# Cross-attention with routed experts: context transposed two steps ahead, quantised rows transposed by DMA

## The edit

The transposed context gets a second pair of tiles and its four turns move from the step before use to two steps before; the turns are counted from a list `PREPARE` that runs ahead of the loop. The transposes of the quantised rows of x and o are issued by SyncE as DMA transposes from one SBUF tile to the other, and the pieces xqT and oqT leave the lists of TensorE and ScalarE. All lists of order are new. The diff, cut:

```diff
     ORDER = {
-        "tensor": ("ctx0 o ctx1 S0 ctx2 xnT ctx3 logits v1 T0 S1 pos T1 v0 T2 k3 T3 S2 PV0 T4 k2 T5 k0 T6 oqT S3 T7 "
-                   "xqT wp T8 v2 T9 PV1 q T10 k1 T11 PV2 qT PV3").split(),
-        "vector": ("o_sums ctx0 o ctx1 M0 ctx2 ctx3 M1 logits LN r_sum r_probs r_top r_id r_expert ln_mv r_chosen "
-                   "r_mask o_top p_pick o_scale M2 p_slot M3 o_inv k3 x_norm M4 x_top p_valid p_row x_scale p_drop1 "
-                   "x_inv p_drop2 M5 k2 M6 k0 M7 wp x1 p_drop3 x1_stats p_int x1_mv h q xn p_next k1 qT").split(),
-        "scalar": ("ctx0 ctx1 ctx2 xnT ctx3 E0 logits E1 T0 T1 v1 E2 E3 v0 T2 k3 T3 T4 E4 k2 T5 E5 PV0 T6 oqT k0 T7 "
-                   "xqT E6 T8 E7 v2 T9 PV1 rms T10 k1 T11 PV2 qT PV3").split(),
-        "gpsimd": ("o o_int x_res ln_mv x_int x1_mv base q rms scatter").split(),
+        "tensor": ("S0 ctx0 xnT v1 o T0 ctx1 S1 ctx2 T1 logits T2 v0 T3 PV0 S2 pos T4 k0 T5 k3 T6 ctx3 S3 wp T7 k2 T8 "
+                   "PV1 q T9 v2 T10 PV2 qT T11 k1 PV3").split(),
+        "vector": ("o_sums M0 M1 ctx0 LN o M2 ln_mv ctx1 logits M3 r_sum r_probs r_top r_id r_expert o_top x_norm "
+                   "o_scale r_chosen o_inv r_mask x_top ctx2 M4 p_pick p_slot M5 p_valid k0 x_scale x_inv k3 M6 wp M7 "
+                   "ctx3 p_row x1 x1_stats k2 x1_mv q p_drop1 h qT p_drop2 p_drop3 xn p_int p_next k1").split(),
+        "scalar": ("ctx0 xnT E0 E1 v1 T0 ctx1 T1 E2 logits T2 E3 ctx2 T3 PV0 v0 T4 E4 k0 E5 T5 k3 ctx3 T6 E6 T7 E7 T8 "
+                   "k2 T9 PV1 rms T10 v2 PV2 T11 qT k1 PV3").split(),
+        "gpsimd": ("o ln_mv o_int x_int x_res x1_mv q base rms scatter").split(),
     }
+    PREPARE = ("ctx0@0 ctx1@0 ctx2@0 ctx3@0 v1@0 v0@0 k0@0 k3@0 k2@0 v2@0 q@0 ctx0@1 ctx1@1 k1@0 ctx2@1 qT@0 ctx3@1").split()
...
-    SHIFT = {"prep": 1, "attend": 0, "tail": -1, "route": -2}
+    SHIFT = {"ctx": 2, "prep": 1, "attend": 0, "tail": -1, "route": -2}
...
-    ctxT = [sb(f"ctxT{i}", [P, DC, MP], F32R) for i in range(2)]
+    ctxT = [None, [sb(f"ctxT1{i}", [P, DC, MP], F32R) for i in range(2)]]
...
+    ctxT[0] = [sb(f"ctxT0{i}", [P, DC, MP], F32R) for i in range(2)]
...
         def store(name, b):
             rows = bass.ds(b * N, N)
-            if name == "xres":
+            if name == "xqT":
+                settled(sp, xq_ready, b + 1)
+                settled(sp, prep_full, turn("q", b - 1)[2])
+                sp.dma_start_transpose(xqT[:, :, :], xq[:, :]).then_inc(xqT_ready, 16)
+            elif name == "oqT":
+                settled(sp, oq_ready, b + 1)
+                settled(sp, tail_full, tail_count("wp", b - 1))
+                sp.dma_start_transpose(oqT[:, :, :], oq[:, :]).then_inc(oqT_ready, 16)
+            elif name == "xres":
...
-        with sp.Fori(1, B - 3) as i:
-            load(i + 3)
-            for name, b in (("xres", i + 1), ("xnT", i - 1), ("rt", i - 1), ("base", i), ("xn", i)):
-                store(name, b)
...
+        with sp.Fori(1, 28) as i:
+            store("xnT", i - 1)
+            load_x(i + 3)
+            store("oqT", i)
+            load_ctx(i + 4)
+            store("xqT", i + 2)
+            store("xres", i + 1)
+            store("base", i)
+            store("xn", i)
+            store("rt", i - 1)
...
             elif name == "x_int":
-                settled(pool, prep_full, turn("xqT", b - 1)[2])
+                settled(pool, xqT_ready, b * 16)
...
             elif name == "o_int":
+                settled(pool, oqT_ready, b * 16)
...
-            elif name == "xqT":
-                bank, _, full = turn("xqT", b)
-                act.wait_ge(prep_full, full)
-                act.activation(xqT[:, :, :].rearrange("p c n -> p (c n)"), prep_ps[bank][:, 0:DC * N // 2].bitcast(BF16),
-                               ACT.Copy).then_inc(prep_done[bank], 1)
...
-            elif name == "xqT":
-                pe.wait_ge(xq_ready, b + 1)
-                out = ps[:, 0:DC * N // 2].bitcast(BF16)
-                for c in range(DC):
-                    last = nc.tensor.transpose(out[:, c * N:(c + 1) * N], xq[:, c * P:(c + 1) * P], identb[0:N, 0:N])
-                last.then_inc(prep_full, 1)
             elif name == "q":
-                pe.wait_ge(prep_done[turn("xqT", b)[0]], turn("xqT", b)[1] + 1)
+                pe.wait_ge(xqT_ready, b * 16 + 16)
...
-            elif name == "oqT":
-                pe.wait_ge(oq_ready, b + 1)
-                out = tail_ps[:, 0:DC * N // 2].bitcast(BF16)
-                for c in range(DC):
-                    last = nc.tensor.transpose(out[:, c * N:(c + 1) * N], oq[:, c * P:(c + 1) * P], identb[0:N, 0:N])
-                last.then_inc(tail_full, 1)
             elif name == "wp":
-                pe.wait_ge(oqT_ready, b + 1)
+                pe.wait_ge(oqT_ready, b * 16 + 16)
```

More of the change, by code:

```diff
@@ L294 @@
-        "gpsimd": ("x_res@30 o@30 o_int@30 x1_mv@30 base@30 rms@30 o@31 x_res@31 o_int@31 scatter@29 x1_mv@31 base@31 "
+        "sync": ("hx hgate hgu1 xnT@29 oqT@30 hd1 hgu2 xres@31 base@30 rt@29 hd2 xn@30 w0 xnT@30 oqT@31 hgu3 base@31 "
+                 "rt@30 hd3 xn@31 xnT@31 hgu4 rt@31 hd4 hgu5 slots0 hd5 hbase slots1 w1 hstore").split(),
[3 rows of a table added]
+                   "D7 U8 G9 D8 U9 G10 D9 U10 prep0 D10").split(),
[9 rows of a table added]
+                   "Wd5 H7 H8 H9 H10 R0 R1 Y0 Y1 Y2 Y3").split(),
[3 rows of a table added]
+                   "L4 logits@31 Wg4 Wu4 L5 Wd4 L6 Wg5 Wu5 Wd5 L7 L8 L9 L10 R0 R1").split(),
@@ L295 @@
+        "gpsimd": ("x_res@30 o@30 o_int@30 x1_mv@30 base@30 rms@30 x_res@31 scatter@29 o@31 o_int@31 x1_mv@31 base@31 "
                    "rms@31 scatter@30 scatter@31 gather0 gather1").split(),
     }
-    PREP_TURNS = {"xqT", "q", "qT"} | {f"ctx{i}" for i in range(DC)} | {f"k{i}" for i in range(NG)} | {f"v{i}" for i in range(KM)}
+    PREP_TURNS = {"q", "qT"} | {f"ctx{i}" for i in range(DC)} | {f"k{i}" for i in range(NG)} | {f"v{i}" for i in range(KM)}
     PREP = PREP_TURNS | {"LN", "ln_mv", "x_norm", "x_top", "x_scale", "x_inv", "x_int"}
@@ L299 @@
     ATTEND = {f"{n}{i}" for n, count in (("S", NG), ("M", H // 2), ("E", H // 2), ("T", NG * KM), ("PV", NG)) for i in range(count)}
-    TAIL_TURNS, ROUTE_TURNS = ["o", "oqT", "wp"], ["xnT", "logits", "pos"]
+    TAIL_TURNS, ROUTE_TURNS = ["o", "wp"], ["xnT", "logits", "pos"]
     ROUTE = set(ROUTE_TURNS) | {"r_sum", "r_probs", "r_top", "r_id", "r_expert", "r_chosen", "r_mask", "p_pick", "p_slot", "p_valid",
                                 "p_row", "p_drop1", "p_drop2", "p_drop3", "p_int", "p_next", "scatter"}
-    SHIFT = {"prep": 1, "attend": 0, "tail": -1, "route": -2}
+    SHIFT = {"ctx": 2, "prep": 1, "attend": 0, "tail": -1, "route": -2}
@@ L318, in attention @@
     x_in, ctx_in = sb("x_in", [N, D]), sb("ctx_in", [KP, KM, D])
-    ctxT = [sb(f"ctxT{i}", [P, DC, MP], F32R) for i in range(2)]
+    ctxT = [None, [sb(f"ctxT1{i}", [P, DC, MP], F32R) for i in range(2)]]
     xh, xq, q = sb("xh", [N, D]), sb("xq", [N, D], BF16), sb("q", [N, D])
     xqT = sb("xqT", [P, DC, N], BF16)
+    sb = Zone(nc, c.after_common, MAP_TOP[1])
+    ctxT[0] = [sb(f"ctxT0{i}", [P, DC, MP], F32R) for i in range(2)]
     sb = Zone(nc, *MAP_K[0])
@@ L390, in attention @@
     o_top_ready, o_quant, o_rounded = sem("o_top_ready"), sem("o_quant"), sem("o_rounded")
-    rstd_step, rstd_ready, xq_ready, q_ready = sem("rstd_step"), sem("rstd_ready"), sem("xq_ready"), sem("q_ready")
+    rstd_step, rstd_ready, xq_ready, xqT_ready, q_ready = (
+        sem(n) for n in ("rstd_step", "rstd_ready", "xq_ready", "xqT_ready", "q_ready"))
     prep_full, prep_hi = sem("prep_full"), sem("prep_hi")
@@ L413, in kind @@
     def kind(name):
-        return "prep" if name in PREP else "attend" if name in ATTEND else "route" if name in ROUTE else "tail"
+        return "ctx" if name[:3] == "ctx" else "prep" if name in PREP else "attend" if name in ATTEND else "route" if name in ROUTE else "tail"
     def steps(eng, order, stage, loop_entered=None, after_step0=None):
@@ L423, in step @@
                     stage(name, s + shift, (k + shift) % 2)
-        step(0, 0, ("prep", "attend"))
+        step(0, 0, ("ctx", "prep", "attend"))
         if after_step0:
             after_step0()
-        step(1, 1, ("prep", "attend", "tail"))
-        step(2, 0, ("prep", "attend", "tail", "route"))
+        step(1, 1, ("ctx", "prep", "attend", "tail"))
+        step(2, 0, ("ctx", "prep", "attend", "tail", "route"))
         with eng.Fori(0, (B - 4) // 2) as i:
@@ L432, in steps @@
             for k in range(2):
-                step(i * 2 + (3 + k), 1 - k, ("prep", "attend", "tail", "route"))
+                step(i * 2 + (3 + k), 1 - k, ("ctx", "prep", "attend", "tail", "route"))
         if loop_entered:
@@ L444, in final @@
                 others(name)
+    TURNS_IN_ALL = len(Attention.PREPARE) + (B - 1) * NT
     def half_of(u):
         return slice((1 - u // DC) * D, (2 - u // DC) * D)
-    def turn(name, b):
-        u = TURNS.index(name)
```

(207 more changed lines are left out.)

9 lines of the change are left out of this document (removed), and 30 rows, old and new, of the table FINAL.

## The computation

```python
def qdq(x):                       # rows to integers of -127..127 and a scale
    s = max(max(abs(x), -1) / 127, 1e-8)
    return clip(round(x / s), -127, 127) * s

xl = layernorm(x)
q = qdq(xl) @ qdq(wq).T + bq
k, v = split(ctx @ wkv.T + bkv)
o = softmax(q k^T / sqrt(32)) v          # 16 heads
x1 = x + qdq(o) @ qdq(wp).T + bp
h = layernorm(x1)
n = w_norm * h * rsqrt(mean(h * h) + 1e-6)
probs, sel = top_k(softmax(n @ w_router), 4)
out = x1 + h + sum over sel (probs * expert(n)) + sigmoid(n @ w_shared_gate) * shared_expert(n)
```

## The kernel as it stood

| what | value |
|---|---|
| median of 3 runs | 2304.71 us |
| the profiled execution, its own time | 2297.92 us |
| its span in the trace | 2296.2 us |
| TensorE busy (PE) | 2226.0 us, 97% |
| VectorE busy (DVE) | 1353.6 us, 59% |
| ScalarE busy (ACT) | 1126.0 us, 49% |
| GpSimd busy (POOL) | 742.1 us, 32% |
| chain that ended last | PE 94%, DVE 2%, DMA 2%, ACT 1% |
| attention loop, 80 to 1140 us: PE busy | 1037.49 us of 1060, granted clock 1.00 |
| final attention stretch, 1140 to 1320 us: PE busy | 165.67 us of 180, granted clock 0.91 |

### Its profile

How to read it: one execution, slowest core, us unless ns; L and a number is a source line. 1 busy time by engine, 2 the same in 40 slices (tenths; PEclk the granted TensorE clock), 3 DMA queues, 4 the chain that set the end, 5 groups by cost and what they waited for, 6 DMA issues and landing times.

```text
span 2296.2 us, 48199 instructions
## 1 busy us (share of the span) xinstructions
PE 2226.0 (97%) x16408; PEld 1888.1 (82%) x16408; DVE 1353.6 (59%) x2901; ACT 1126.0 (49%) x2684; POOL 742.1 (32%) x837
## 2 busy tenths in 40 slices
PE   6899999999999999999989999999998999999999
PEld 4788888888888888888867899999997888888887
DVE  4456666666666666665657476667666643443433
ACT  2566676666667666666664255555553110110100
POOL 1134434444444344444424133223322411211110
PEclk9899999999999999999979999999999999999999
DMA  4011211211212112112144577677767532322121
GB/s 128 23 58 46 63 51 50 67 47 53 61 44 62 51 50 67 48 53 63 38 122 122 167 246 244 224 236 249 242 222 240 167 105 73 92 73 92 55 73 37
DMA packets 167642, 241.35 MB, mean 105 GB/s; under 512 B 52416, under 2 KB 98496, under 8 KB 167584
## 3 DMA queue, kind: packets, MB, share of 16 engines
q1 hardware_dynamic: 149408, 194.36, 26.4%
q0 software_dynamic: 18176, 46.21, 6.9%
HBM read 193.11 MB, written 47.41 MB: 105 GB/s over the span
## 4 chain that ended last, share of the span: by engine, by line
PE 94%; DVE 2%; DMA 2%; ACT 1%; SPq 1%; issue 1%; POOL 0%; ACTq 0%; DVEq 0%; POOLq 0%
PE prep_ps L55 37%; PE s_ps L55 21%; PE pt_ps L1084 8%; PE pt_ps L55 8%; PE s_ps L1075 4%; PE tail_ps L1095 4%; PE tail_ps L55 2%; PE prep_ps L1034 2%; PE prep_ps L1059 1%; PE tail_ps L1122 1%; PE tail_ps L1112 1%; PE tail_ps L1101 1%; PE prep_ps L1064 1%; ACT xnT L975 1%; PE tail_ps L1350 1%
## 5 line engine op out<-in xcount | busy, mean ns | idle before, releaser
L55 PE MATMUL prep_ps<-wkvT,ctxT 128*125 128x512 f32 x1152 | 300.7, 411 | 4.2 <-DVE ctxT L668 3.8
L713 DVE TENSOR_REDUCE neg_max<-s_ps 112x2 f32<-112x750 f32 x256 | 237.7, 930 | 104.5 <-PE s_ps L1075 104.5
L55 PE MATMUL prep_ps<-ctxT,wkvT 128*128 128x376 f32 x1536 | 294.8, 341 | 1.3 <-DVE kT L698 1.3
L960 ACT ACTIVATE pT<-pt_ps 125x448 f32<-125x448 f32 x384 | 210.3, 548 | 163.2 <-PE pt_ps L1084 140.5
L953 ACT ACTIVATE probs<-s_ps,neg_max 112x375 f32<-112x375 f32 x512 | 289.3, 583 | 0.8 <-DVE neg_max L713 0.8
L55 PEld LDWEIGHTS prep_ps<-ctxT,wkvT 128*128 128x128 f32 x1536 | 258.7, 188 | 1.9 <-DVE kT L698 1.6
L55 PEld LDWEIGHTS prep_ps<-wkvT,ctxT 128*125 128x125 f32 x1152 | 212.2, 191 | 56.4 <-DVE ctxT L668 3.1
L1084 PEld LDWEIGHTS pt_ps<-ident,probs 112*125 112x125 f32 x1536 | 217.1, 192 | 43.3 <-issue 13.8
L1591 POOL DMA_INDIRECT picked<-expert_rows,rows x112 | 111.0, 991 | 433.6 <-DVE total L1703 360.1
L1084 PE MATMUL pt_ps<-ident,probs 112*125 112x112 f32 x1536 | 241.6, 280 | 4.8 <-ACT pT L960 4.6
L1335 POOL DMA_INDIRECT xg<-xn_rows,slots x64 | 126.9, 1983 | 304.1 <-DMA slots<-slot_tokens 274.0
(11 more groups left out here) (239 smaller groups left out, 4549.6 us busy)
## 6 DMA issues: line engine op xcount, KB each, us to landing
ctx_in<-in_ctx_dram SPq DMA_DIRECT2D x32, 750.0 KB
gate_in<-in_L_ffn_w_gate_dram SPq DMA_DIRECT2D x32, 704.0 KB, 4.7
up_in<-in_L_ffn_w_up_dram SPq DMA_DIRECT2D x32, 704.0 KB, 6.2
down_in<-in_L_ffn_w_down_dram SPq DMA_DIRECT2D x32, 512.0 KB, 7.1
expert_rows<-y SPq DMA_DIRECT2D x32, 512.0 KB, 2.7
x_in<-in_x_dram SPq DMA_DIRECT2D x32, 224.0 KB, 2.6
x_res<-in_x_dram SPq DMA_DIRECT2D x32, 224.0 KB, 2.7
base_rows<-base SPq DMA_DIRECT2D x32, 224.0 KB
```

Source lines behind the costliest of these rows:

```text
L55: done = nc.tensor.matmul(out, left[i], right[j], start=first and n == 0, stop=last and n == 2)
L713: dve.tensor_reduce(neg_max[:, 2 * p:2 * p + 2], s_ps[0:N, two, 0:M], axis=AX.X, op=ALU.max, negate=True).then_inc(max_ready, 1)
L960: act.activation(pT[u // KM % 2][:, u % KM, :], pt_ps[0:KP, 0:HG * N], ACT.Copy).then_inc(pt_done, 1)
```

## On the chip

The edit cost 6.8% of the run time.

| | before | after |
|---|---|---|
| median | 2303.32 us (4 runs) | 2458.37 us (4 runs, 2456.71 to 2461.19) |
| span of the profiled execution | 2296.2 us | 2455.0 us |

The ratio is 1.068, with a 95% interval of 1.0655 to 1.0706: the kernel is slower by 155 us.

What follows compares the result with a forecast made beforehand. TensorE was taken to set the pace, busy 1037.5 of 1060 us. About 12 us from removed transposes plus 14.0 us of logits' wait, less 2 us for a spare context, gave 24 us of gain: 2281 us, range 2262 to 2335.

Steps and rivals of the forecast that it cites:

- both suffice for an ordinary transfer: DMA transposes in the new order: oq's has some 9 us before wp's product, xq's about 6 us before q.
- strongest way to a slower kernel: xq's transpose queues behind the 750 KB context load on SyncE; q stalls 3 us in 29 steps, about 2368 us.
- The two transposes of TensorE: Transposes of xq and oq leave TensorE: 0.19 us each, about 12 us gained over 31 to 32 steps.
- The wait of the logits for ScalarE's copy: Router logits move further from the transpose of xn, so their wait, 14.0 us over 29 steps, should go.
- Start and final stretch: Before and after the loop: taken as even, since more orders change there than the forecast could price.

## Afterwards

### Why the forecast of a gain was wrong

**The main cause.** The change lets SyncE issue the next batch's context load, 750 KB, 0.7 us ahead of the DMA transpose of xq. The transpose then lands after 8.2 us (median) where it needs 2.3 us with the load behind it, and TensorE, which comes to q 4.4 us after the issue, waits 4.0 us in a step. Exchanging these two issues and nothing else took the kernel from 2458.4 to 2270.0 us: the 155 us of loss became a gain of 31 us against the kernel before, 2300.75 us beside it.

**The step that failed: "both suffice for an ordinary transfer".** The forecast counted about 6 us between the issue of xq's transpose and q, and took that as enough. The slack is 4.4 us (540.53 to 544.93 us in the trace), and behind the context load the transpose takes 8.2 us. The forecast had named this load as its strongest way to a slower kernel and gave all slower outcomes together a chance of one in four; the order of the two issues stood in the diff, and at 127 GB/s the load takes 6 us, so a slack of 6 us was no reason to expect no wait. For oq's transpose, which has no context load ahead of it, the same step held, though its slack is about 5 us and not the 9 counted: it lands after 2.4 us, and TensorE waited for it once, for 0.4 us.

**The mechanism named for that way was half right.** It said that the transpose queues behind the load in SyncE's queue. With the load (as many bytes, of another batch) issued by ScalarE on another queue at nearly the same moment, the transpose still took 8.1 us and the kernel 2454.0 us. With the load in the old place but cut by partitions, so that the DMA engines were busy to nine tenths instead of three, it took 4.6 us and the kernel 2287.1 us. So what they share is DMA engines, and not only a queue. The load of 125 partitions keeps about a third of the 16 busy for some 6 us. Of the 448 packets of 256 bytes in a transpose behind it, 308, eleven sixteenths, pass at once, and 140, five sixteenths, when the load is over; from the separate queue the same 140 pass among the load's packets, late too. The transpose is complete only with its last part. That the 140 are those of the very engines that carry the load is read from these counts, as the trace does not list packets by engine.

**The price of that way was mis-sized: 2368 us forecast, 2458 us measured.** The forecast had 29 waits of 3 us, 87 us; they were 4.0 us long, 116.7 us in all. It had nothing for the clock. Behind a wait of that length TensorE's granted clock was 0.50, the 1.2 GHz level: q took 1.96 us instead of 1.0, and the turns behind it were slow too. The loop is 185.5 us longer than with the two issues exchanged, so 68.8 us come on top of the waits; TensorE was busy for 68.3 us more in the loop, with the same number of products. With only two thirds of the load ahead the wait was 1.8 us in a step, and this second price was 12.5 us for the whole loop: it does not grow in proportion to the wait.

**The gains were there, and larger than forecast.** Forecast were 24 us over the loop, or 0.8 us in a step. With the issues exchanged the loop is 43 us shorter than before, and a step in its middle takes 33.68 us against 35.31, 1.63 us less. The two transposes of TensorE occupied 0.30 and 0.20 us by the starts of successive pieces (forecast 0.19 each). The wait of the logits for ScalarE's copy, 14.0 us in all, went as forecast. That makes 0.50 and 0.48 us in a step; no run tries the other 0.65 us apart, and their cause is not shown.

**Start and final stretch were left even; they cost 16 us.** The start is 2.7 us longer. From the last q to the end 13.6 us were lost, and 12.1 us also with the issues exchanged, which is why, with a start longer by 3.3 us, 43 us gained in the loop left 28 in the span. There ScalarE waits 9.0 us for a shared-expert weight ahead of the exponentials (5.1 us before), and TensorE 13.3 us for those exponentials. Both are figures of the kernel as changed, read from its trace, and no run changed them alone. That 2270 us with the issues exchanged comes near the 2281 us forecast is in part luck: a gain too low in the forecast and a loss left out of it offset each other.

### What to carry to other kernels

When a small transfer comes onto the path of the engine that sets the pace, ask which large transfer is in flight at its issue, on any queue, and put the small one first. Look at how many DMA engines a load keeps busy: one transfer of 125 partitions ran at about 128 GB/s, the same bytes cut into 112 and 13 partitions at 250 to 400 GB/s, and the transpose beside the first landed after 8.2 us, beside the second after 4.6. A wait of the pace-setting engine can cost more than its length, so read the granted clock behind it.

### What the runs showed of the hardware

- A DMA transpose of a 112x512 bf16 tile from one SBUF tile to another lands in 2.3 to 2.4 us from issue, and its issue keeps SyncE for 1.2 us.
- A separate queue gave the transpose no protection: 8.1 us beside a load on ScalarE's queue, 8.2 us behind the load in SyncE's. In both, 308 of its 448 packets of 256 bytes passed at once and 140 late.
- An ordinary load is slower too beside the context load: that of x_res, 224 KB, landed in 4.7 us when it followed the context load by some 4 us (the kernel with xq's transpose ahead of that load), and in 2.7 us in the kernel before, where it followed by some 10 us.
- With waits of 4.0 us in a step TensorE's mean granted clock from 80 to 1140 us was 0.92; with waits of 1.8 us it was 0.99, as without them.
